# A decoder layer on one core: the attention steps of every engine placed anew between the FFN's chunks

### What is the reference?

```python
def _L0_attn_ref(x, Wq, bq, Wk, bk, Wv, bv, Wo, bo):
    local_out = _chunk_attention(x, Wq, bq, Wk, bk, Wv, bv, WINDOW)          # WINDOW = 16
    ...
    xv = x_pad.reshape(B, Lp // DILATION, DILATION, D).transpose(0, 2, 1, 3)  # DILATION = 3
    ...
    a = _chunk_attention(x_atrous, Wq, bq, Wk, bk, Wv, bv, WINDOW)
    ...
    return _linear(local_out + atrous_out, Wo, bo)
...
def _L0_xattn_ref(image_features, text_features, Wq, bq, Wk, bk, Wv, bv):
    ...
    weights = jax.nn.softmax(scores, axis=-1)
    attended = jnp.einsum('bqk,bkh->bqh', weights, value)
...
def _L0_ffn_ref(hidden_states, w_router, w_gating, w_gate, w_up, w_down):
    ...
    h = jax.nn.silu(g) * u
    expert_out = jnp.einsum('ebsf,efh->ebsh', h, w_down)
    cw = router_probs * gate_weights
    ...
    out = jnp.einsum('ebsh,bse->bsh', expert_out, cw)
...
x = _layernorm(x + _L0_attn_ref(x, ...), axis=-1)
x = _layernorm(x + _L0_xattn_ref(x, ctx_768, ...), axis=-1)
x = _layernorm(x + _L0_ffn_ref(x, ...), axis=-1)
```

### What does the change do?

Only the table AT is rewritten; no step is added, taken away or altered. On TensorE the steps stand at 19 different (chunk, place) slots instead of 21: the scores of the last block and of the first two sequences are together at (3, 0), and the output projection follows the keys and values of the cross attention at (16, 1). Queries, keys and values (qk, vn) stand at (0, 0) on TensorE and ScalarE. SyncE loads the next group's x and ctx (xl) at (0, 0) instead of (8, 0), ahead of the values' way through DRAM (vs, vd), and the next rows of x (xb) at (31, 1).

```diff
--- before.py
+++ after.py
@@ -102,24 +102,24 @@
 
 
 AT = {
-    "PE": {("qk",): (1, 0), ("vn",): (1, 0), ("sc_last",): (3, 1), ("sc", 0): (3, 2),
-        ("sc", 1): (3, 2), ("sc", 2): (7, 1), ("sc", 3): (7, 1), ("av", 0, 0, 0): (11, 1), ("av", 0, 0, 1): (12, 0),
+    "PE": {("qk",): (0, 0), ("vn",): (0, 0), ("sc_last",): (3, 0), ("sc", 0): (3, 0), ("sc", 1): (3, 0),
+        ("sc", 2): (7, 0), ("sc", 3): (7, 0), ("av", 0, 0, 0): (11, 1), ("av", 0, 0, 1): (12, 0),
         ("av", 0, 1, 0): (12, 2), ("av", 0, 1, 1): (13, 1), ("av", 1, 0, 0): (14, 0), ("av", 1, 0, 1): (14, 2),
-        ("av", 1, 1, 0): (15, 1), ("av", 1, 1, 1): (16, 0), ("kv",): (16, 1), ("wo",): (16, 2), ("x1t",): (19, 1),
-        ("qx",): (19, 2), ("sx",): (20, 0), ("pt",): (21, 2), ("ax",): (23, 1), ("x2t",): (27, 1), ("rt",): (28, 0)},
-    "ACT": {("qk",): (1, 0), ("vn",): (1, 2), ("kp",): (2, 2), ("exps", 0): (6, 1),
-        ("exps", 1): (10, 1), ("oc",): (15, 2), ("kv",): (16, 1), ("ln1",): (18, 0), ("x1t",): (18, 1),
-        ("qx",): (19, 1), ("ex",): (20, 2), ("pt",): (22, 1), ("ln2",): (26, 1), ("x2t",): (27, 2),
-        ("cw",): (28, 0), ("th",): (29, 2)},
-    "DVE": {("xt",): (0, 0), ("qk",): (0, 1), ("k2",): (1, 1), ("sc_last",): (3, 0), ("sm", 0): (4, 0), ("rs", 0): (6, 1),
-        ("sm", 1): (8, 0), ("tr", 0): (9, 2), ("rs", 1): (11, 0), ("tr", 1): (12, 0), ("ot",): (15, 2),
-        ("wo",): (16, 1), ("sx",): (19, 1), ("pt",): (22, 0), ("ax",): (23, 2), ("rt",): (27, 2), ("cw2",): (28, 1),
-        ("tl",): (31, 0)},
-    "POOL": {("xt",): (0, 2), ("qe_last",): (2, 0), ("qe", 0): (2, 0), ("qe", 1): (2, 1), ("qe", 2): (4, 2),
-        ("qe", 3): (5, 2), ("nm", 0): (7, 2), ("nm", 1): (10, 0), ("pow1",): (16, 2), ("x1t",): (20, 0),
-        ("pow2",): (24, 2)},
-    "SP": {("xl",): (8, 0), ("vs",): (1, 0), ("vd", "L", 0): (2, 2), ("vd", "L", 1): (4, 2), ("vd", "A", 0): (6, 2),
-        ("vd", "A", 1): (7, 1), ("st",): (19, 2), ("cs",): (28, 1), ("xb",): (26, 0)}}
+        ("av", 1, 1, 0): (15, 1), ("av", 1, 1, 1): (16, 0), ("kv",): (16, 1), ("wo",): (16, 1), ("x1t",): (19, 2),
+        ("qx",): (20, 1), ("sx",): (21, 0), ("pt",): (22, 2), ("ax",): (23, 1), ("x2t",): (27, 1), ("rt",): (28, 0)},
+    "ACT": {("qk",): (0, 0), ("vn",): (0, 0), ("kp",): (0, 1), ("exps", 0): (6, 1), ("exps", 1): (10, 1),
+        ("oc",): (16, 1), ("kv",): (16, 1), ("ln1",): (18, 1), ("x1t",): (19, 0), ("qx",): (20, 0),
+        ("ex",): (21, 2), ("pt",): (22, 2), ("ln2",): (26, 1), ("x2t",): (27, 2), ("cw",): (28, 1),
+        ("th",): (29, 1)},
+    "DVE": {("xt",): (0, 0), ("qk",): (0, 0), ("k2",): (1, 0), ("sc_last",): (1, 2), ("sm", 0): (3, 1),
+        ("rs", 0): (7, 0), ("sm", 1): (7, 2), ("tr", 0): (9, 1), ("rs", 1): (10, 1), ("tr", 1): (11, 2),
+        ("ot",): (16, 0), ("wo",): (16, 2), ("sx",): (21, 0), ("pt",): (22, 0), ("ax",): (23, 1), ("rt",): (27, 2),
+        ("cw2",): (28, 1), ("tl",): (31, 0)},
+    "POOL": {("xt",): (0, 0), ("qe", 0): (0, 1), ("qe_last",): (1, 1), ("qe", 1): (1, 1), ("qe", 2): (3, 2),
+        ("qe", 3): (6, 1), ("nm", 0): (7, 1), ("nm", 1): (10, 0), ("pow1",): (16, 2), ("x1t",): (20, 1),
+        ("pow2",): (24, 0)},
+    "SP": {("xl",): (0, 0), ("vs",): (0, 0), ("vd", "L", 0): (3, 2), ("vd", "L", 1): (4, 2), ("vd", "A", 0): (5, 0),
+        ("vd", "A", 1): (6, 2), ("st",): (17, 2), ("cs",): (29, 0), ("xb",): (31, 1)}}
 
 
 def steps_of(engine):
```

### Where does the old version spend its time?

One profiled execution on the slowest core, in us unless ns is written; L12 is line 12 of the kernel. 1 busy time (PEld: TensorE's weight loads), 2 busy tenths in 40 slices (PEclk: granted clock), 3 DMA queues, 4 the chain that ended last, 5 costly groups with the idle time before them and its releaser, 6 DMA issues.

```text
span 1560.9 us, 42148 instructions
## 1 busy us (share of the span) xinstructions
PE 1488.4 (95%) x16774; PEld 1182.9 (76%) x16774; DVE 881.4 (56%) x1786; ACT 967.3 (62%) x1700; POOL 1130.1 (72%) x956
## 2 busy tenths in 40 slices
PE   3579999999999999999999999999999999999996
PEld 3457787777778787787878788777777787777775
DVE  4155665746556474665747466574656657465543
ACT  2345757656575666667666666765667576566753
POOL 5556876868678686867868687686868768686776
PEclk7579999999999999999999999999999999999998
DMA  4311121302212121121212112131221312121110
GB/s 123 108 45 42 41 60 28 65 29 50 44 36 58 41 57 30 52 49 35 58 39 52 38 42 59 29 64 36 46 48 40 61 27 64 30 50 35 28 41 21
DMA packets 190966, 74.13 MB, mean 47 GB/s; under 512 B 136498, under 2 KB 172340, under 8 KB 190772
## 3 DMA queue, kind: packets, MB, share of 16 engines
q1 hardware_dynamic: 189536, 71.01, 19.4%
q10 hardware_dynamic: 1236, 0.44, 0.1%
HBM read 59.55 MB, written 11.83 MB: 46 GB/s over the span
## 4 chain that ended last, share of the span: by engine, by line
PE 90%; ACT 3%; issue 2%; POOL 2%; DVE 1%; ACTq 0%; DMA 0%; POOLq 0%; DVEq 0%
PE ring L609 15%; PE ring L611 14%; PE ring L610 14%; PE y_ps L609 8%; PE y_ps L610 7%; PE y_ps L611 7%; PE pair L543 7%; PE pair L463 6%; PE pair L472 2%; ACT big L682 1%; PE pair L573 1%; PE pair L579 1%; PE pair L591 1%; PE pair L561 1%; PE pair L480 1%
## 5 line engine op out<-in xcount | busy, mean ns | idle before, releaser
L1110 POOL TENSOR_TENSOR hL<-sh,hH 128x512 fp32r<-128x512 f32 x512 | 659.0, 1292 | 276.0 <-ACT hH L782 273.1
L795 ACT ACTIVATE sh<-ring 128x512 f32<-128x512 f32 x512 | 306.1, 598 | 435.7 <-PE ring L611 434.9
L1008 DVE TENSOR_TENSOR sh<-sh,ring 128x512 f32<-128x512 f32 x512 | 348.8, 681 | 316.3 <-PE ring L611 213.4
L609 PE MATMUL ring<-x2H,wH 128*128 128x512 f32 x1024 | 425.2, 415 | 3.7 <-DVE x2L L958 3.7
L610 PE MATMUL ring<-x2L,wH 128*128 128x512 f32 x1024 | 400.3, 391 | 0.0
L611 PE MATMUL ring<-x2H,wL 128*128 128x512 f32 x1024 | 400.2, 391 | 0.0
L782 ACT CAST hH<-sh 128x512 fp32r<-128x512 f32 x512 | 313.7, 613 | 2.4 <-DVE sh L1008 1.0
L609 PEld LDWEIGHTS ring<-x2H,wH 128*128 128x128 f32 x1024 | 192.8, 188 | 47.5 <-issue 7.6
L611 PEld LDWEIGHTS ring<-x2H,wL 128*128 128x128 f32 x1024 | 192.5, 188 | 42.4
L610 PEld LDWEIGHTS ring<-x2L,wH 128*128 128x128 f32 x1024 | 193.2, 189 | 36.6 <-issue 3.6
L609 PE MATMUL y_ps<-hH,wH 128*128 128x512 f32 x512 | 214.8, 419 | 3.3 <-POOL hL L1110 2.1
(11 more groups left out here) (126 smaller groups left out, 1602.5 us busy)
## 6 DMA issues: line engine op xcount, KB each, us to landing
cwb<-cwd SPq DMA_DIRECT2D x128, 256.0 KB, 3.4
x_cut<-in_x SPq DMA_DIRECT2D x64, 64.0 KB, 2.8
xb<-in_x SPq DMA_DIRECT2D x16, 256.0 KB, 2.8
v_loc<-vS SPq DMA_DIRECT2D x64, 64.0 KB, 1.8
Vst<-v_loc SPq DMA_DIRECT2D x128, 32.0 KB, 1.9
out<-yo SPq DMA_DIRECT2D x16, 256.0 KB, 3.9
v_atr<-vS SPq DMA_DIRECT2D x48, 64.0 KB, 2.0
Vst<-v_loc SPq DMA_DIRECT2D x192, 8.0 KB, 1.8
```

What stands on the lines that cost most here:

```text
L609: nc_pe.matmul(dst, wH[(slice(None), *w)][:, a:a + P], rh, start=start, stop=False)
L795: sc.activation(sh[:, n % 4, :], ring[2 * (NCH * f + n) % 3][:, :], ACT.Silu).then_inc(silu_ready, 1)
L1008: ve.tensor_tensor(sh[:, n % 4, :], sh[:, n % 4, :], ring[(2 * (NCH * f + n) + 1) % 3][:, :], ALU.mult)\
L1110: po.tensor_tensor(hL[:, n % 4, :], sh[:, n % 4, :], hH[:, n % 4, :].bitcast(F32), ALU.subtract)\
```

### How long did it take before?

| | |
|---|---|
| median of 3 runs | 1563.64 us (1563.4 to 1564.88) |
| the profiled execution: time, span | 1562.7 us, 1560.9 us |
| mean granted TensorE clock | 0.973 |
| TensorE matmuls (PE) busy | 1488.4 us, 95% |
| weight loads (PEld) busy | 1182.9 us, 76% |
| GpSimd (POOL) busy | 1130.1 us, 72% |
| ScalarE (ACT) busy | 967.3 us, 62% |
| VectorE (DVE) busy | 881.4 us, 56% |
| chain that ended last | PE 90%, ACT 3%, issue 2%, POOL 2%, DVE 1% |

### What was predicted before the run?

The prediction took TensorE to bound the kernel; -4.5 us for switches, +2.5 for waits and +1.5 for the first turn gave about -0.5, and with some small waits vanishing 1562.0 us, range 1555 to 1569.

### Did it help?

New time over old: 0.9932, so faster.

| | before | after |
|---|---|---|
| median | 1564.26 us (1563.4 to 1565.19, 4 runs) | 1554.43 us (1553.8 to 1555.07, 4 runs) |
| ratio to before, 95% interval | | 0.9932 (0.9918 to 0.9945) |
| span of the profiled execution | 1560.9 us | 1553.2 us |
| TensorE matmuls busy | 1488.4 us | 1477.1 us |
| first router matmul (L602) starts at | 86.1 us | 89.2 us |

What follows compares the result with a forecast made beforehand.

Steps and rivals of the forecast that it cites:

- TensorE has hardly a gap, so that only switches can be saved: Mid-run: TensorE busy 95% of the span, so the change sums switches saved and waits made.
- some small waits: Whole kernel: waits of before that may also vanish, moving the sum from about -0.5 us to a forecast of 1562.0 us.
- Two groups fewer, at 0.1 to 0.2 us for a switch, give 3 to 6 us: TensorE, 15 turns beside an FFN: two of 21 groups per turn saved, 3 to 6 us less.
- Waiting 0.25 us per turn for the turned x: Start of each turn: query matmul waits for VectorE to turn x, up to 3.7 us over 15 turns.
- extra wait for GpSimd's expanded queries: Before the scores: GpSimd, expanding the queries with little room, may add a tenth or two to the wait.
- The first turn 1.5 us longer: First turn, no FFN to hide behind: next x and ctx loads precede the values' store, weight pieces come later; +1.5 us.
- The strongest way to the other side: First turn: next loads ahead of the values delay it by their full 9 us, so the kernel takes 1570 us.

### Why was the prediction wrong?

The measured outcome is 9.8 us faster (ratio 0.9932, 0.9918 to 0.9945), where 1562.0 us and a range down to 1555 were given for the kernel after. The main cause is the cross attention's new places: with those alone the kernel before took 1552.2 us in place of 1564.4, 12.2 us less than it, with the number of TensorE groups unchanged.

- **TensorE has hardly a gap, so that only switches can be saved: this step failed.** The prediction's sum had switches saved and new waits added, and for waits of before that vanish only the words "some small waits" and about 1 us in the whole kernel. In the kernel before, TensorE waited three times in every turn in the cross attention, for the normalised x1, for ScalarE's copy of its transposes and for ScalarE's copy of the cross queries, 0.86 us in all by the two traces. It was in the trace of before: the router-to-router distance was 92.11 us, and blocks of three FFN matmuls, 0.68 us by themselves and 0.78 behind a group, took 0.93, 0.92 and 1.34 us around these steps. TensorE's list of waits was empty for this stretch, and the share of busy time was 95%: the records of matmuls overlap (0.39 us long, 0.23 us apart, their ends modelled), so that a wait inside the stream shows only as a larger distance between starts. The dependent steps needed 1.33 us (x1 transposes to cross queries) and 1.90 us (cross queries to cross scores) from start to start, as a ScalarE copy of 0.6 to 0.7 us lies between. A step with one FFN block behind it fills only 0.35 + 0.78 us and 0.46 + 1.10 us of that. With two blocks the waits were gone. Moving only the cross scores one block later in the kernel before made it 7.0 us faster, 0.33 us per turn. The Trainium skill, Perfetto Trace Analysis, section on the per-instruction lifecycle, says that semaphore waits fall outside the window of an instruction that the profiler reports; the trace agrees: the transposes that waited until 613.24 us are recorded only from then on.
- **All FFN matmuls stood behind these waits.** A late copy on ScalarE, which is busy for 62% of the span, held the FFN matmuls behind it in TensorE's list as well, though these did not need it; the Trainium skill, TensorE: Matmul & The Clock Gate, section The mechanism, states that matmuls start and end strictly in program order. The trace agrees: in the kernel before, the matmuls start in one and the same order in all 14 turns from the second router group on, and no FFN matmul behind a waiting step started ahead of it.
- **Two groups fewer, at 0.1 to 0.2 us for a switch, give 3 to 6 us: the total about right by luck, the parts wrong.** With the merge of the scores alone undone the kernel took 5.5 us more than the change (0.43 us per turn); with the merge of the output projection alone undone 0.35 us more, which the times don't resolve (0.05 us per turn). The prediction took entering a group to cost as much as leaving it. For the output projection entering costs nothing: it starts 0.23 us behind the last FFN matmul, the distance of two FFN matmuls. What leaving it costs, 0.08 us, the merge loses again, as the values ahead of it hold TensorE for 0.87 us instead of 0.79. A score group starts 0.32 us behind the last FFN matmul. What a group costs depends on what stands in it, and a count of groups does not price it.
- **Waiting 0.25 us per turn for the turned x: right, the size a little low.** The block of three FFN matmuls before the query matmul grew by 0.27 us and the query matmul by 0.10 us. With queries and values one FFN block later the turn was 0.35 us shorter and the kernel took 1549.4 us, 5 us less than with the change. The extra wait for GpSimd's expanded queries did not come.
- **The first turn 1.5 us longer: right in direction, 3.07 us measured.** The strongest way to the other side, that the loads of the next x and ctx delay the whole first turn by their 9 us, did not come: on SyncE's queue the values' store began at 21.39 us in place of 18.77, 2.6 us later, as the queue had stood free before it. With these loads put back behind the values, the first turn, counted from its first query matmul, was 76.0 us against 77.2 with the change and 73.5 before. The rest goes with the second exp on ScalarE, which stands 4.8 us later, behind a weight piece loaded later, and is in the chain that ended last; by which of the moved steps is open.

Put together: 15 x (0.86 + 0.37 - 0.37) = 12.9 us less by the block distances (cross attention, merged scores, turned x), 3.1 us more for the first turn, so 9.8 us, as measured. That it agrees to the tenth is luck: the interval of the measured gain is 8.6 to 12.8 us.

### What carries over to other kernels?

Where one engine is the bound and others feed it through short chains, measure each chain from the start of one step to the start of the dependent one, and put at least that much independent work between them; a block too few costs its shortfall in every turn. Read such waits from the distances between starts against that of an undisturbed block, for neither busy time nor the list of waits showed them here. A step moved to the very start of a turn has to be checked against the engine that prepares its input there: one block later was worth 5 us here.

### What did the runs show of the hardware?

- Of the same 80 score matmuls, the split into two groups with FFN matmuls between cost 0.37 us (3.33 us for 3.19, and the FFN block between 0.91 us for 0.68), while splitting off the output projection cost 0.05 us per turn. A score group starts 0.32 us behind the last FFN matmul, the output projection 0.23 us behind it. Why the two differ was not tried.
- Two 512-column float32 matmuls leave a tail: the FFN block behind them took 1.10 us where behind most other groups it took 0.78. Most of it is their own time: up to the first FFN matmul they hold TensorE for 0.46 us, where two such matmuls before two others (L480 before L481) hold it for 0.86.
- In three of the eight profiled executions (the kernel after, the one with the cross attention's places alone, the one with the scores split again) the granted clock fell to 1.2 GHz once in mid-run, for 3.4 us. Each time TensorE had stopped for 1.2 to 1.4 us in an attention-value group, and had run again for 0.4 to 1.7 us when the clock fell. In the kernel after the stop and the fall together cost 2.6 us. A stop of 1.47 us in the kernel with the output projection apart was not followed by a fall.
